# Low parts of split weights by plain subtractions, and the first tile's up products in native float32

### What does this kernel compute?

```python
x = x + tanh(g_xattn) * wkv(time_decay, time_first, k=layernorm(x), v=ctx)   # decayed softmax-like scan over 256 steps
n = layernorm(x)
logits = n @ gate_w.T                                   # 8 experts, the two best, shares that sum to 1
down = einsum('td,ebd->teb', n, wd) + bd                # 512 -> 128 for each expert
h = gelu(down) * combine[:, :, None]
expert_out = einsum('teb,edb->td', h, wu) + combine @ bu
shared = gelu(n @ ws_d.T + bs_d) @ ws_u.T + bs_u        # a ninth expert with the share 1
x = x + tanh(g_ffn) * (expert_out + shared)
```

### What was edited?

The down weights' low parts become twelve subtractions, raw minus high, one for each group and block c of 128 input channels: ten on GpSimd, the last two on VectorE. The up weights' high parts are all copied on ScalarE and their low parts are nine subtractions on GpSimd. The accumulating DMAs and the negations are gone. Tile 0's up products no longer use split operands: `h_all` and `wu_raw` go in as float32, nine products in place of 27, and tile 0 has no `h_lo`. The split up weights are first used by tile 1, where the order of the three kinds of product is now high x high, high x low, low x high.

```diff
--- before.py
+++ after.py
@@ -21,7 +21,6 @@
 WD_COLS = NC * sum(GROUP)
 SLOT = P + 1
 KB = 64
-DMA_UP = 2
 EPS = 1e-5
 
 
@@ -81,6 +80,7 @@
         n_hi = sb("n_hi", [P, NC, P], F32R)
         n_lo = sb("n_lo", [P, NC, P], F32R)
         act_h = sb("act_h", [P, NG, PER_G, BOT])
+        h_all = sb("h_all", [P, NH, P])
         h_hi = sb("h_hi", [P, NH, P], F32R)
         h_lo = sb("h_lo", [P, NH, P], F32R)
         combT = sb("combT", [P, P], F32R)
@@ -129,14 +129,18 @@
             before = sum(len(q) for q in PARTS[:t])
             return before + (len(PARTS[t]) if part < 0 else part + 1)
 
+        def low_to(t, g):
+
+            return NG * (t - 1) + g + 1
+
         small_in, bu_in, bd_in = sem("small_in"), sem("bu_in"), sem("bd_in")
         x_in = [sem(f"x_in{t}") for t in range(NT)]
         ctx_in = [sem(f"ctx_in{t}") for t in range(NT)]
         wd_in = [sem(f"wd_in{g}") for g in range(NG)]
         wu_in = [sem(f"wu_in{g}") for g in range(NG)]
         out_done = [sem(f"out_done{t}") for t in range(NT)]
-        wd_hi_done, wd_neg_done = sem("wd_hi_done"), [sem(f"wd_neg_done{g}") for g in range(NG)]
-        wu_hi_done, wu_neg_done = [sem(f"wu_hi_done{g}") for g in range(NG)], sem("wu_neg_done")
+        wd_hi_done, wd_lo_late = sem("wd_hi_done"), sem("wd_lo_late")
+        wu_hi_done = sem("wu_hi_done")
         wd_lo_done = [sem(f"wd_lo_done{g}") for g in range(NG)]
         wu_lo_done = [sem(f"wu_lo_done{g}") for g in range(NG)]
         bu_zero, bu_hi_done, bu_done = sem("bu_zero"), sem("bu_hi_done"), sem("bu_done")
@@ -284,9 +288,11 @@
                 pe.wait_ge(n_lo_done, t + 1)
                 for c in range(NC):
                     nc.tensor.matmul(acc, n_lo[:, c, :], wd_at(wd_hi, g, c), start=False, stop=False)
-                if t == 0:
-                    pe.wait_ge(wd_lo_done[g], 16)
                 for c in range(NC):
+                    if t == 0 and (g < NG - 1 or c < NC // 2):
+                        pe.wait_ge(wd_lo_done[g], c + 1)
+                    elif t == 0:
+                        pe.wait_ge(wd_lo_late, c - NC // 2 + 1)
                     if t >= 1 and g == NG - 1 and c == NC // 2:
                         transpose_h(t, 0)
                     nc.tensor.matmul(acc, n_hi[:, c, :], wd_at(wd_lo, g, c), start=False, stop=False)
@@ -299,14 +305,18 @@
                 j = NG * t + g
                 pe.wait_ge(scale_done, j + 1)
                 if j >= 2:
-                    pe.wait_ge(h_lo_done, j - 1)
+                    pe.wait_ge(h_out_done, j - 1)
+                    if j - 2 >= NG:
+                        pe.wait_ge(h_lo_done, j - 1 - NG)
                 for i in range(PER_G):
                     last = nc.tensor.transpose(hT_ps[:, j % 2, i * P:(i + 1) * P], act_h[:, g, i, :], ident)
                 last.then_inc(hT_done, 1)
 
             def transpose_shares(t):
                 pe.wait_ge(parts_step, 2 * t + 2)
-                pe.wait_ge(h_lo_done, NG * t + 1)
+                pe.wait_ge(h_out_done, NG * t + 1)
+                if t >= 1:
+                    pe.wait_ge(h_lo_done, low_to(t, 0))
                 nc.tensor.transpose(hT_ps[0:KB, t % 2, GROUP_H:GROUP_H + P],
                                     parts[:, t, :, :].rearrange("p k e -> p (k e)").bitcast(F32),
                                     ident)
@@ -317,33 +327,37 @@
                     pe.wait_ge(bu_done, 1)
                 nc.tensor.matmul(up_ps[:, :], combT[:, :], bu[:, :], start=False, stop=False)
 
-            def up_first(t, g):
+            def up_plain(g):
+                pe.wait_ge(h_out_done, g + 1)
+                pe.wait_ge(wu_in[g], 16)
+                if g == NG - 1:
+                    add_shares(0)
+                for i in range(PER_G * g, PER_G * (g + 1)):
+                    last = nc.tensor.matmul(up_ps[:, :], h_all[:, i, :], wu_raw[:, i, :], start=(i == 0),
+                                            stop=(i == NH - 1))
+                last.then_inc(up_done, 1)
+
+            def up(t, g):
                 j = NG * t + g
-                if g == 0 and t >= 1:
+                if g == 0:
                     pe.wait_ge(fin_done, t)
                 pe.wait_ge(h_out_done, j + 1)
-                if t == 0:
-                    pe.wait_ge(wu_hi_done[g], PER_G)
                 at = range(PER_G * g, PER_G * (g + 1))
+                if t == 1:
+                    pe.wait_ge(wu_hi_done, PER_G * (g + 1))
                 for i in at:
                     nc.tensor.matmul(up_ps[:, :], h_hi[:, i, :], wu_hi[:, i, :], start=(i == 0), stop=False)
-                pe.wait_ge(h_lo_done, j + 1)
+                if t == 1:
+                    pe.wait_ge(wu_lo_done[g], PER_G)
                 for i in at:
-                    nc.tensor.matmul(up_ps[:, :], h_lo[:, i, :], wu_hi[:, i, :], start=False, stop=False)
+                    nc.tensor.matmul(up_ps[:, :], h_hi[:, i, :], wu_lo[:, i, :], start=False, stop=False)
                 if g == NG - 1:
                     add_shares(t)
-
-            def up_last(t, g):
-                if t == 0:
-                    pe.wait_ge(wu_lo_done[g], 16 if g < DMA_UP else PER_G)
-                for i in range(PER_G * g, PER_G * (g + 1)):
-                    last = nc.tensor.matmul(up_ps[:, :], h_hi[:, i, :], wu_lo[:, i, :], start=False,
+                pe.wait_ge(h_lo_done, low_to(t, g))
+                for i in at:
+                    last = nc.tensor.matmul(up_ps[:, :], h_lo[:, i, :], wu_hi[:, i, :], start=False,
                                             stop=(i == NH - 1))
                 last.then_inc(up_done, 1)
-
-            def up(t, g):
-                up_first(t, g)
-                up_last(t, g)
 
             pe.wait_ge(small_in, 16)
             keep_warm(4)
@@ -365,14 +379,12 @@
             transpose_h(0, 0)
             transpose_y(1)
             transpose_h(0, 1)
-            up_first(0, 0)
+            up_plain(0)
             transpose_shares(0)
             transpose_h(0, 2)
-            up_first(0, 1)
+            up_plain(1)
             transpose_normed(1)
-            up_first(0, 2)
-            for g in range(NG):
-                up_last(0, g)
+            up_plain(2)
             for t in range(1, NT):
                 for g in range(NG):
                     if t == 1 and g == 1:
@@ -454,9 +466,10 @@
             def h_out(t, g):
                 j = NG * t + g
                 act.wait_ge(hT_done, j + 1)
-                if t >= 1:
+                to = h_hi if t >= 1 else h_all
+                if t >= 2:
                     act.wait_ge(up_done, j - NG + 1)
-                nc.scalar.activation(h_hi[:, PER_G * g:PER_G * (g + 1), :].rearrange("p i n -> p (i n)"),
+                nc.scalar.activation(to[:, PER_G * g:PER_G * (g + 1), :].rearrange("p i n -> p (i n)"),
                                      hT_ps[:, j % 2, 0:GROUP_H], ACT.Copy).then_inc(h_out_done, 1)
 
             def shares_copy(t):
@@ -473,11 +486,6 @@
                 nc.scalar.activation(wd_pair(wd_hi, g, half), wd_pair(wd_raw, g, half),
                                      ACT.Copy).then_inc(wd_hi_done, 1)
 
-            def down_negate(g, half):
-                act.wait_ge(wd_in[g], 16)
-                nc.scalar.activation(wd_pair(wd_lo, g, half), wd_pair(wd_raw, g, half),
-                                     ACT.Copy, scale=-1.0).then_inc(wd_neg_done[g], 1)
-
             def place_bias(k, half, ready):
                 act.wait_ge(ready, 1)
                 nc.scalar.dma_start(bd[k:k + 1, NE:].rearrange("o (n b) -> o n b", b=BOT).bitcast(F32),
@@ -485,7 +493,7 @@
 
             def up_high(i):
                 act.wait_ge(wu_in[i // PER_G], 16)
-                nc.scalar.activation(wu_hi[:, i, :], wu_raw[:, i, :], ACT.Copy).then_inc(wu_hi_done[i // PER_G], 1)
+                nc.scalar.activation(wu_hi[:, i, :], wu_raw[:, i, :], ACT.Copy).then_inc(wu_hi_done, 1)
 
             nc.scalar.preload_act_table_set(EXP_TANH)
             act.wait_ge(small_in, 16)
@@ -521,8 +529,6 @@
             scan_copy(1, 1)
             norm_hi(0)
             down_high(2, 1)
-            down_negate(2, 0)
-            down_negate(2, 1)
             exp_k(2)
             reciprocals(1, 0)
             nc.scalar.preload_act_table_set(GELU_TANH)
@@ -530,16 +536,20 @@
             gelu(0, 0)
             gelu(0, 1)
             gelu(0, 2)
+            for i in range(PER_G):
+                up_high(i)
             h_out(0, 0)
-            up_high(6)
+            up_high(3)
+            up_high(4)
             h_out(0, 1)
-            up_high(7)
-            up_high(8)
+            up_high(5)
             act.wait_ge(bu_in, 16)
             act.wait_ge(bu_zero, 1)
             nc.scalar.activation(bu[0:KB, :], bu_raw[:, :], ACT.Copy).then_inc(bu_hi_done, 1)
             shares_copy(0)
             h_out(0, 2)
+            for i in range(6, NH):
+                up_high(i)
             scan_copy(2, 0)
             scan_copy(2, 1)
```

(111 more changed lines are left out.)

### Where does the old version spend its time?

One profiled execution on the slowest core, in us unless ns is written; L12 is line 12 of the kernel. 1 busy time (PEld: TensorE's weight loads), 2 busy tenths in 40 slices (PEclk: granted clock), 3 DMA queues, 4 the chain that ended last, 5 costly groups with the idle time before them and its releaser, 6 DMA issues.

```text
span 112.4 us, 1350 instructions; the slowest of 8 cores (110.3 to 112.4 us)
## 1 busy us (share of the span) xinstructions
PE 86.7 (77%) x442; PEld 75.3 (67%) x442; DVE 78.9 (70%) x162; ACT 49.1 (44%) x95; POOL 36.9 (33%) x39
## 2 busy tenths in 40 slices
PE   0689920881797835981999999939998999999970
PEld 0669910771696725851879997728997888998850
DVE  5438999999888997815999594799496935445120
ACT  4586868140679111853361974602934130214200
POOL 3204029788549966985231010020002010010000
PEclk9999998555579996569599999999999999999997
DMA  3799999999999319106600200000200000200002
GB/s 71 141 295 304 290 319 349 332 288 270 210 209 212 74 35 210 38 0 140 140 0 0 93 6 0 0 0 0 93 0 0 6 0 0 93 3 0 0 0 93
DMA packets 3596, 12.12 MB, mean 108 GB/s; under 512 B 427, under 2 KB 582, under 8 KB 3590
## 3 DMA queue, kind: packets, MB, share of 16 engines
q1 hardware_dynamic: 2834, 8.09, 23.4%
q0 software_dynamic: 720, 3.95, 17.3%
q10 hardware_dynamic: 36, 0.01, 0.0%
HBM read 7.04 MB, written 1.05 MB: 72 GB/s over the span
## 4 chain that ended last, share of the span: by engine, by line
PE 29%; DVE 16%; POOL 7%; issue 5%; ACT 3%; DVEq 0%; POOLq 0%; ACTq 0%
PE up_ps L329 5%; PE up_ps L340 5%; PE up_ps L332 5%; POOL wu_lo L880 4%; PE down_ps L292 3%; PE down_ps L279 3%; PE down_ps L286 3%; PE hT_ps L304 2%; DVE wu_lo L699 2%; DVE nd L626 2%; POOL wu_hi L878 2%; DVE nd L617 1%; DVE act_h L709 1%; DVE h_lo L717 1%; DVE recip L638 1%
## 5 line engine op out<-in xcount | busy, mean ns | idle before, releaser
L332 PE MATMUL up_ps<-wu_hi,h_lo 128*128 128x512 f32 x36 | 11.8, 440 | 2.8 <-DVE h_lo L717 2.8
L213 PE MATMUL up_ps<-sm 128*128 128x128 f32 x70 | 10.6, 318 | 3.9 <-DMA sm<-smalls 3.9
L329 PE MATMUL up_ps<-wu_hi,h_hi 128*128 128x512 f32 x36 | 12.9, 471 | 0.0
L213 PEld LDWEIGHTS up_ps<-sm 128*128 128x128 f32 x70 | 10.2, 233 | 3.9 <-DMA sm<-smalls 3.9
L279 PE MATMUL down_ps<-wd_hi,n_hi 128*128 128x384 f32 (+1 forms) x48 | 11.7, 374 | 0.6 <-ACT n_hi L436 0.6
L292 PE MATMUL down_ps<-wd_lo,n_hi 128*128 128x384 f32 (+1 forms) x48 | 11.3, 347 | 1.0 <-DMA wd_lo<-wd_raw 1.0
L332 PEld LDWEIGHTS up_ps<-wu_hi,h_lo 128*128 128x128 f32 x36 | 7.4, 211 | 5.5 <-DVE h_lo L717 3.7
L286 PE MATMUL down_ps<-wd_hi,n_lo 128*128 128x384 f32 (+1 forms) x48 | 10.6, 343 | 0.0
L279 PEld LDWEIGHTS down_ps<-wd_hi,n_hi 128*128 128x128 f32 x48 | 9.6, 211 | 1.2 <-issue 0.9
L617 DVE TENSOR_TENSOR_SCAN nd<-decay_row,nd 128x516 f32<-128x516 f32 x8 | 10.2, 1272 | 0.2
L864 POOL TENSOR_SCALAR wd_lo<-wd_hi 128x1568 fp32r<-128x1568 f32 (+1 forms) x2 | 8.5, 4269 | 4.9 <-ACT wd_hi L473 4.9
(11 more groups left out here) (94 smaller groups left out, 176.1 us busy)
## 6 DMA issues: line engine op xcount, KB each, us to landing
wu_raw<-w_up SPq DMA_DIRECT2D x3, 768.0 KB, 16.6
wd_raw<-w_down SPq DMA_DIRECT2D x2, 768.0 KB, 12.3
wd_lo<-wd_raw POOLq DMA_DIRECT2D x2, 768.0 KB, 7.4
wu_lo<-wu_raw POOLq DMA_DIRECT2D x2, 768.0 KB, 5.7
xs<-x SPq DMA_DIRECT2D x4, 256.0 KB, 6.5
cv<-ctx SPq DMA_DIRECT2D x4, 256.0 KB, 9.3
out<-xs SPq DMA_DIRECT2D x4, 256.0 KB, 2.2
wd_raw<-w_down SPq DMA_DIRECT2D x1, 784.0 KB, 8.9
```

The costliest lines, as they stand in the source:

```text
L213: nc.tensor.matmul(up_ps[:, 0:P], ident, ident, start=True, stop=True)
L329: nc.tensor.matmul(up_ps[:, :], h_hi[:, i, :], wu_hi[:, i, :], start=(i == 0), stop=False)
L332: nc.tensor.matmul(up_ps[:, :], h_lo[:, i, :], wu_hi[:, i, :], start=False, stop=False)
```

### What were the times without the change?

| what | value |
|---|---|
| time, median of 3 runs | 114.32 us (114.31 to 115.14) |
| the profiled execution: time, span of its slowest core | 114.55 us, 112.4 us |
| spans of the eight cores | 110.3 to 112.4 us |
| busy: TensorE, VectorE, ScalarE, GpSimd | 86.7, 78.9, 49.1, 36.9 us |
| software DMA queue (the accumulating DMAs) | 3.95 MB, 17.3% of 16 engines |
| granted TensorE clock, tenths, 40 slices of 2.81 us | 9999998555579996569599999999999999999997 |
| tile 0's up products (L329, L332, L340) | 45.5 to 59.4 us |
| three float32r products of 512 columns, in the chain that ended last, at full clock | 0.70 us |
| tile 1's, 2's, 3's first down product | 59.4, 78.5, 94.4 us |
| TensorE's waits for the accumulating DMAs, 20 to 66 us | 1.0 us, 2 times |
| `weigh_ctx` on GpSimd (L849, a product of two 128x512 tiles), mean | 1.29 us |
| `first` (L683) on VectorE in tile 1 | 0.23 us |
| `normed` (L661) on VectorE | four: 4.32 us once, 0.55 us in tile 1 |

### Faster or slower?

Change in run time: -7.0%.

| what | before | after |
|---|---|---|
| time, median | 114.73 us (114.31 to 115.29, 4 runs) | 106.72 us (106.3 to 107.12, 4 runs) |
| ratio after / before | | 0.930, 95% interval 0.923 to 0.937 |
| profiled execution: time, span of its slowest core | 114.55, 112.4 us | 106.98, 104.9 us |
| busy: TensorE, VectorE, ScalarE, GpSimd | 86.7, 78.9, 49.1, 36.9 us | 84.6, 74.2, 50.4, 37.6 us |
| software DMA queue | 3.95 MB | none |

The stages are the starts in the timelines of the slowest core of each profiled execution (the 78.5 and 94.4 us of the table before are those of the chain that ended last). GpSimd works as long as before (36.9 and 37.6 us); what changed is how its work is cut. The lead grows to some 10.5 us where tile 1's down products start, falls to 7.3 us in tile 2's, and stays near that to the end (7.5 us of span).

The account below looks back on a forecast made before the run. The prediction took the part before tile 1's down products to be bound by a chain through GpSimd and VectorE, not one engine's load; its terms summed to net -9.9 us, giving 104.0 us, range 100.5 to 108.5.

Parts of the forecast that it names:

- first stall: Tile 0's `normed`, 4.32 us beside a GpSimd negation for 0.55 elsewhere, TensorE idle 2.92 us behind it: -3.8 us.
- second stall: Tile 0's `first`, 4.03 us beside the next negation for 0.23 elsewhere, TensorE idle 3.14 us behind it: -3.1 us.
- waits for accumulating DMAs: TensorE's waits for the accumulating DMAs, which the change removes: -1.0 us.
- third stall: TensorE idle 2.65 us for tile 0's `h_lo`, queued behind a `normed` whose `rs` came late from GpSimd: -2.6 us.
- clock -2.0: Products of 43 to 50 us ran at a granted clock of 0.5 to 0.6 after the idles; regaining it: -2.0 us.
- native products +1.6: Nine native float32 products at 7.7 to 8.0 us beside 27 x 0.233 = 6.3: +1.6 us.
- ScalarE and `rs` +1.0: ScalarE's six further high parts ahead of and between `h_hi` copies, and `rs` waits behind three up pieces: +1.0 us.
- no piece holds VectorE longer than about 1.3 us: GpSimd's subtractions, estimated at 1.0 us per down piece and 1.3 per up piece, hold VectorE at most about 1.3 us.
- The way it could have ended slower: GpSimd's 22 us of subtractions each slow VectorE by their length, float32 products at half clock (+8 us): about 118 us.

### Why was the prediction right, and where its sum was off?

**The outcome.** A time of 104.0 us (100.5 to 108.5) was forecast from 114.3; measured were 106.72 from 114.73, 8.0 us less in place of 9.9 to 10.3. The mechanism was the forecast one, VectorE held by GpSimd's long negations. That the sum came so near is in part luck: tile 0's up products gave 2.3 us more than was booked, the stretch ahead of them (from the transposes of `normed` to the first `hT`) 1.7 us less, and the tiles behind took back 3.1 us that were booked at nothing.

**The main cause.** Two things together, both shown. First, in the kernel before GpSimd's negations of 1536 and 1568 columns (4.1 to 4.5 us each) held a VectorE operation for nearly their whole length, and two of these holds lay on tile 0's path: `normed`, 4.32 us for 0.55, and `first`, 4.03 us for 0.23. Cut into pieces, with all else as before, the negations let `normed` through in 1.52 us and `first` in 0.24, tile 0's `hT` transposes started 2.6 us sooner (counted from VectorE's second scan of tile 0), and the kernel took 111.67 us (one execution, beside 114.20). Second, with native float32 products tile 0 needs neither `h_lo` nor the up weights' low parts: with the products split again in the kernel after, the same early start was followed by 7.1 us of waiting for the low parts, and the kernel took 114.06 us, 0.9996 of the kernel before. The change works because the small pieces free VectorE and the native products give the pieces time to be late. The down weights' part alone gave 112.19 us (one execution), the up weights' part alone 109.62 us. No run has the native products with the long negations and accumulating DMAs left as they were, so what the second thing gives without the first is open.

The Trainium skill's page "SBUF — State Buffer", section "Who interferes with whom", says that GpSimd and VectorE contend when the VectorE operation is in a two-port mode, or has two SBUF inputs while GpSimd's reads SBUF, and that the loser blocks for the whole instruction. The traces agree: `normed` was held (4.32 us for 0.55), and so was `recip` with its two SBUF inputs when only the down weights' part was changed (3.59 us for 0.69), while `xs`, which reads PSUM, took 0.75 us in the kernel after at 39.06 us with GpSimd busy from 37.70 to 41.74, and 0.75 us at 62.00 us with GpSimd idle.

**Step: the first stall is worth 3.8 us.** Right. The transposes of `normed` start at 24.01 us for 27.80, and 3.6 us sooner counted from VectorE's second scan.

**Step: the second stall is worth 3.1 us, and the waits for accumulating DMAs 1.0.** Too high together. Both lie between the transposes of `normed` and the first `hT`; it took 15.7 us before and 13.2 after, 2.4 less in place of 4.1. `first` still takes 0.80 us and `gap` 0.56 beside GpSimd's pieces, and VectorE has two down subtractions (2.22 us) in that stretch; TensorE's idle time ahead of `hT` fell from 3.14 to 2.30 us, not to nothing. The DMA waits went (0.69 and 0.28 us), but in their place TensorE waited 0.50 and 0.22 us for GpSimd's down subtractions.

**Step: third stall -2.6, clock -2.0, native products +1.6, ScalarE and `rs` +1.0, so -2.0 for tile 0's up products.** Too low: from the first `hT` to the end of these products 15.9 us became 11.6, 4.3 less (with the 0.4 us of the one long record taken off). The idle time of 2.65 us went. The clock gave more than was booked: the granted clock over the stretch was 0.70 before and 0.86 after, which is some 3 us (an estimate: the lost share of the clock times the length, 4.8 less 1.6 us). The native products cost 1.4 us more than the split ones. And the +1.0 for ScalarE and `rs` did not show: TensorE waited for nothing in the stretch, and VectorE's wait for `rs` fell from 3.66 to 0.75 us. The term of the native products had nearly the right price (0.86 us each, nine are 7.7) and the wrong role: it was booked as a cost of 1.6 us, while taking the native products back cost 7.3 us. The forecast had said that the up pieces have slack until tile 1, and did not ask what gave them that slack. The third stall was described as a queue behind `rs`; with `rs` moved ahead in the kernel before, the time stayed (0.999), as the negation then held `normed` 4.33 us. The queue and the hold are the same 4 us of GpSimd.

The Trainium skill's page "FP8 and Floating Point Precision", section "TensorE Precision Notes", gives four passes for a true float32 product. The trace is near it: 0.86 us for 512 columns, 3.7 times the 0.233 us of a float32r product of as many at the same clock.

**Step: the sum ends with tile 0's up products, and what the tiles behind give back is left to the range.** This is where the forecast of 104 missed 106.7. In tile 1's down products the lead was 10.5 us, more than the whole sum; in tile 2's it was 7.3. Of the 3.1 us:

- 1.6 us went before tile 1's second `hT` transposes. VectorE reached the end of tile 0 (its `xs` from `up_ps`, 51.15 us for 61.27) 10.1 us sooner, 0.4 less than TensorE, and from there to tile 1's first scaling it took 4.6 us, 3.3 before. GpSimd's last three pieces lay beside that routing: `first` 1.07 and `both` 1.21 us for 0.23 each. TensorE waited 1.39 to 1.43 us on every core, at most 0.45 before. With these three pieces left out both operations took 0.23 us, the wait was at most 0.18 us on cores 0 to 3, and the spans of these cores fell by about 1 us (0.7 to 1.3); for the slowest core, which sets the time, a gain was not shown (106.09 us, one execution).
- 1.5 us went between these transposes and tile 2's down products with `n_lo`, and it is the clock. In the kernel after TensorE was idle 1.39 and then 2.12 us, and the granted clock was 0.58 from 68 to 72 us, on the slowest core: three float32r products took 1.2 to 1.3 us in place of 0.7. In the kernel before the idle times were 0.18 and 1.69 us, and the clock stayed at full speed. Five cores of the kernel after lost clock there and took 12.8 us for the stretch; cores 1, 4 and 7 kept the full clock behind the same two idle times and took 11.3 us, as every core of the kernel before did. What tips it is left open.

**Step: no piece holds VectorE longer than about 1.3 us.** Right for single operations (1.06 to 1.22 us), but the pieces hold one operation after another. Tile 0's quotient shows it. Before, one operation was held:

```profile
16.25 4.46 POOL L864 TENSOR_SCALAR wd_lo<-wd_hi 128x1568 fp32r<-128x1568 f32 x1 [4.87 <-ACT wd_hi L473]
```

```profile
16.71 3.35 DVE L640 TENSOR_TENSOR nd<-nd,recip 128x256 f32<-128x256 f32 x1
```

After, four in a row took 1.06, 1.12, 1.12 and 1.09 us in place of 0.42, 0.43, 0.43 and 0.27. That is 2.8 us against 2.9, and the second part of `y` came 0.25 us sooner only. It is not the cutting that fails there: with only the negations cut into pieces and no subtractions, the same quotient lost 0.3 us in all (one operation 0.72 us for 0.43). GpSimd's subtractions held all four VectorE operations beside them; its negations of as many columns, with three beside them, held one. Why is not shown.

**The way it could have ended slower: every subtraction holds VectorE for its own length, and the native products run at half clock, about 118 us.** It came in part only. The stretch with the first three native products (37.3 to 42.6 us) had a granted clock of 0.68, the other six ran at full clock, and TensorE waited for no VectorE operation from the first `hT` transposes to the last of them.

### What carries over to other kernels?

When a VectorE operation takes many times its usual length, look at what GpSimd started just ahead of it: the price of a long GpSimd operation is VectorE's path, not GpSimd's load, and moving the queue about only changes which operation pays. Cut such work into pieces or put it where VectorE reads PSUM, and look at the row of short operations beside it, not at the longest alone: here four subtractions cost the quotient as much as one long negation had, while the same negation in pieces cost it almost nothing. When work is moved off the path to a slower engine, ask which first consumer still needs it; here doing without the low parts in the first tile, at 7.7 us of TensorE time for 6.3, decided over the whole gain. And before a lead in one core's timeline is taken for a gain, count it from a point ahead of the change: with the negations cut, 1.2 us of a lead of 3.8 lay in where the core began.

### What did the runs show of the hardware that was not expected?

- GpSimd's subtractions and VectorE's operations took turns: each short VectorE operation took about the length of one piece (1.1 us), and GpSimd gave up less: four subtractions of 392 columns took 4.47 us, and 3.8 would be had by the 3.76 us of three with 512 columns (an estimate by columns). With negations in pieces it was the other way round: VectorE's operations of the quotient kept their length but for 0.3 us, and GpSimd took 5.21 us for 4.46 there and 5.78 for 4.08 in the next group.
- On GpSimd the subtraction of two inputs costs no more for a column than the negation of one: 1.25 us for 512 columns (3.76 us for three), and 4.1 us for 1536.
- VectorE's scan, with two SBUF inputs, is stretched too: 1.61 us beside the pieces, 1.22 us without.
